# The last stage of a fused graph network kernel: transposed silu, bias and residual as matrix products, roots as powers on GpSimd

### Which function is being tuned?

```python
def _layernorm(h, gamma, beta):            # inside the layer
    mu = jnp.mean(h, axis=-1, keepdims=True)
    var = jnp.mean(jnp.square(h - mu), axis=-1, keepdims=True)
    return (h - mu) * jax.lax.rsqrt(var + EPS) * gamma + beta
...
    out = jnp.zeros((num_nodes, heads, C), h.dtype).at[dst].add(msg)   # heads = 2, C = 128
    return jnp.mean(out, axis=1) + b
...
h = _gat_conv(h, src, dst, gat_w, att_src, att_dst, gat_b, num_nodes, HEADS)
h = _silu(_layernorm(h, ln_gamma, ln_beta))
...
x = _layernorm(x + h)                      # plain, without gamma and beta
```

### What does the change do?

The bias of the layer is put into TensorE's sum as a product with one row (the sum of head 0's weights times twice the bias, which the later scale turns back into the bias). The two heads are joined in VectorE's scaling, which reads ScalarE's half. The roots and reciprocals become one power of -0.5 on GpSimd. ScalarE normalises with scale and bias, TensorE transposes the result, and silu runs with gamma and beta as scale and bias of each partition. TensorE transposes back by a product with the identity and adds the residual in the same bank of PSUM. Both GpSimd additions, VectorE's two passes for gamma and beta, and its reciprocals are gone.

```diff
+        b2 = sbt(ph, "b23", [128, 128])
+        gc = sbt(ph, "gc3", [128, 2])
...
+        hs = sbt(ph, "hs3", [128, 2, 512])
...
         H = [[pst(ph, f"H{h}{k}", [128, 512]) for k in range(2)] for h in range(2)]
-        DN = pst(ph, "DN", [128, 512])
+        HT = [pst(ph, f"HT3{k}", [128, 512]) for k in range(2)]
+        YT = [pst(ph, f"YT{k}", [128, 512]) for k in range(2)]
+        DN = HT[0]
...
-            for k, t in enumerate(("gatb", "gamma", "beta")):
-                e.dma_start(gb[:, k, :], d[t].partition_broadcast(128)).then_inc(w, 16)
+            e.dma_start(b2[32:33, :], d["gatb"].rearrange("(a n) -> a n", a=1)).then_inc(w, 16)
+            for k, t in enumerate(("gamma", "beta")):
+                e.dma_start(gc[:, k:k + 1], d[t].rearrange("(p o) -> p o", o=1),
+                            allow_slow_non_contiguous=True).then_inc(w, 16)
...
-            e.wait_ge(w, 64)
+            e.wait_ge(s_rd, 1)
 
             def mm(g):
                 c, n, nb = cols(g)
                 q = g % 2
                 if g >= 2:
+                    e.wait_ge(s_a, g - 1)
                     e.wait_ge(s_t, g - 1)
-                    e.wait_ge(s_a, g - 1)
+                for h in (1, 0):
+                    for b in range(nb):
+                        cc = slice(c.start + b * 128, c.start + (b + 1) * 128)
+                        m = e.matmul(H[h][q][:, b * 128:(b + 1) * 128], acc[:, 1 + h, cc], gw[:, h * 128:(h + 1) * 128],
+                                     start=True, stop=(h == 1))
+                        if h == 0:
+                            m = e.matmul(H[h][q][:, b * 128:(b + 1) * 128], acc[32:33, 3, cc], b2[32:33, :],
+                                         start=False, stop=True)
+                m.then_inc(s_mm, 1)
+
+            def across(g):
+                nb = cols(g)[2]
+                e.wait_ge(s_z, g + 1)
+                if g >= 2:
+                    e.wait_ge(s_h, g - 1)
                 for b in range(nb):
-                    cc = slice(c.start + b * 128, c.start + (b + 1) * 128)
-                    for h in range(2):
-                        m = e.matmul(H[h][q][:, b * 128:(b + 1) * 128], acc[:, 1 + h, cc], gw[:, h * 128:(h + 1) * 128],
-                                     start=True, stop=True)
-                m.then_inc(s_mm, 1)
-
-            steps(NG, [(0, mm)])
+                    m = e.transpose(HT[g % 2][:, b * 128:(b + 1) * 128], tt[:, g % R, b, :], ident[:, :])
+                m.then_inc(s_ht, 1)
+
+            def back(g):
+                c, n, nb = cols(g)
+                q = g % 2
+                e.wait_ge(s_x[g % R], 16 * (g // R + 1))
+                if g >= 2:
+                    e.wait_ge(s_out, g - 1)
+                e.matmul(YT[q][:, 0:n], ident[:, :], x1[:, g % R, 0:nb, :].rearrange("p b f -> p (b f)"),
+                         start=True, stop=False)
+                e.wait_ge(s_h, g + 1)
+                for b in range(nb):
+                    c = slice(b * 128, (b + 1) * 128)
+                    m = e.matmul(YT[q][:, c], hs[:, q, c], ident[:, :], start=False, stop=(b == nb - 1))
+                m.then_inc(s_y, 1)
+
+            steps(NG, [(0, mm), (2, across), (2, back)])
...
+            e.wait_ge(w, 64)
+            ch(e.tensor_scalar(b2[32:33, :], b2[32:33, :], 2.0, None, ALU.mult))
             ch.raises(s_rd)
...
             def stats(g, k, src):
                 nb, q = cols(g)[2], g % R
                 for b in range(nb):
-                    ch(e.bn_stats(bn[:, b, :], src[:, q, b, :]))
+                    ch(e.bn_stats(bn[:, k, b, :], src(b)))
                 ch.sync()
                 for b in range(nb):
-                    ch(e.bn_aggr(mv[:, k, q, b, :], bn[:, b, :]))
-                ch.sync()
-                ch(e.tensor_scalar(rs[:, k, q, 0:nb], mv[:, k, q, 0:nb, 1], EPS, None, ALU.add))
+                    ch(e.bn_aggr(mv[:, k, q, b, :], bn[:, k, b, :]))
+                ch.sync()
+                ch(e.tensor_scalar(ve[:, k, q, 0:nb], mv[:, k, q, 0:nb, 1], EPS, None, ALU.add))
                 ch.raises(s_f[k])
 
-            def inverse(g, k):
-                nb, q = cols(g)[2], g % R
-                e.wait_ge(s_rs[k], g + 1)
-                ch(e.reciprocal(rs[:, k, q, 0:nb], rs[:, k, q, 0:nb]))
-                ch.sync()
+            def shift(k):
+                def f(g):
+                    nb, q = cols(g)[2], g % R
+                    e.wait_ge(s_rs[k], g + 1)
+                    ch(e.scalar_tensor_tensor(nm[:, k, q, 0:nb], mv[:, k, q, 0:nb, 0], -1.0, rs[:, k, q, 0:nb],
+                                              ALU.mult, ALU.mult))
+                    ch.raises(s_nm[k])
+                return f
 
             def head0(g):
                 nb, q = cols(g)[2], g % R
                 e.wait_ge(s_mm, g + 1)
+                e.wait_ge(s_a, g + 1)
+                if g >= R:
+                    e.wait_ge(s_ht, g - R + 1)
                 for b in range(nb):
                     ch(e.scalar_tensor_tensor(tt[:, q, b, :], H[0][g % 2][:, b * 128:(b + 1) * 128],
-                                              scale(g, 0, b), gb[:, 0, :], ALU.mult, ALU.add))
+                                              scale(g, 0, b), tu[:, q, b, :], ALU.mult, ALU.add))
                 ch.raises(s_t)
-
-            def stats0(g):
-                e.wait_ge(s_p, g + 1)
-                stats(g, 0, tt)
-
-            def norm0(g):
-                nb, q = cols(g)[2], g % R
-                inverse(g, 0)
-                for b in range(nb):
-                    ch(e.scalar_tensor_tensor(tt[:, q, b, :], tt[:, q, b, :], mv[:, 0, q, b, 0:1], gb[:, 1, :],
-                                              ALU.subtract, ALU.mult))
-                ch.sync()
-                for b in range(nb):
-                    ch(e.scalar_tensor_tensor(zz[:, q, b, :], tt[:, q, b, :], rs[:, 0, q, b:b + 1], gb[:, 2, :],
-                                              ALU.mult, ALU.add))
-                ch.raises(s_z)
+                stats(g, 0, lambda b: tt[:, q, b, :])
 
             def stats1(g):
                 e.wait_ge(s_y, g + 1)
                 if g >= R:
                     e.wait_ge(s_out, g - R + 1)
-                stats(g, 1, yy)
-
-            def shift(g):
-                nb, q = cols(g)[2], g % R
-                inverse(g, 1)
-                ch(e.scalar_tensor_tensor(nm[:, q, 0:nb], mv[:, 1, q, 0:nb, 0], -1.0, rs[:, 1, q, 0:nb], ALU.mult, ALU.mult))
-                ch.raises(s_n)
-
-            steps(NG, [(0, head0), (4, shift), (2, norm0), (1, stats0), (3, stats1)])
+                stats(g, 1, lambda b: YT[g % 2][:, b * 128:(b + 1) * 128])
+
+            steps(NG, [(2, shift(0)), (1, head0), (4, shift(1)), (3, stats1)])
...
         @blk.gpsimd
         def _(e):
-            def mean(g):
-                nb, q = cols(g)[2], g % R
-                e.wait_ge(s_t, g + 1)
-                e.wait_ge(s_a, g + 1)
-                e.tensor_tensor(tt[:, q, 0:nb, :], tt[:, q, 0:nb, :], tu[:, q, 0:nb, :], ALU.add).then_inc(s_p, 1)
-
-            def residual(g):
-                nb, q = cols(g)[2], g % R
-                e.wait_ge(s_h, g + 1)
-                e.wait_ge(s_x[q], 16 * (g // R + 1))
-                if g >= R:
-                    e.wait_ge(s_out, g - R + 1)
-                e.tensor_tensor(yy[:, q, 0:nb, :], zz[:, q, 0:nb, :], x1[:, q, 0:nb, :], ALU.add).then_inc(s_y, 1)
-
-            steps(NG, [(0, mean), (2, residual)])
+            e.memset(mh[:, :], -0.5).then_inc(s_mh, 1)
+            e.wait_ge(s_mh, 1)
+
+            def power(k):
+                def f(g):
+                    nb, q = cols(g)[2], g % R
+                    e.wait_ge(s_f[k], g + 1)
+                    if g >= R:
+                        e.wait_ge(s_z if k == 0 else s_out, g - R + 1)
+                    e.tensor_tensor(rs[:, k, q, 0:nb], ve[:, k, q, 0:nb], mh[:, 0:nb], ALU.pow).then_inc(s_rs[k], 1)
+                    e.wait_ge(s_rs[k], g + 1)
+                return f
+
+            steps(NG, [(1, power(0)), (3, power(1))])
 
         @blk.scalar
         def _(e):
             e.wait_ge(s_rd, 1)
+            e.activation(du[0:1, 0:1], gc[0:1, 0:1], ACT.Silu)
 
             def head1(g):
                 nb, q = cols(g)[2], g % R
                 e.wait_ge(s_mm, g + 1)
                 if g >= R:
-                    e.wait_ge(s_p, g - R + 1)
+                    e.wait_ge(s_t, g - R + 1)
                 for b in range(nb):
                     m = e.activation(tu[:, q, b, :], H[1][g % 2][:, b * 128:(b + 1) * 128], ACT.Identity, scale=scale(g, 1, b))
                 m.then_inc(s_a, 1)
 
-            def root(k):
-                def f(g):
-                    nb, q = cols(g)[2], g % R
-                    e.wait_ge(s_f[k], g + 1)
-                    e.activation(rs[:, k, q, 0:nb], rs[:, k, q, 0:nb], ACT.Sqrt).then_inc(s_rs[k], 1)
-                return f
+            def z(g):
+                nb, q = cols(g)[2], g % R
```

(45 more changed lines are left out.)

### Where does the old version spend its time?

One profiled execution on the slowest core, in us unless ns is written; L12 is line 12 of the kernel. 1 busy time (PEld: TensorE's weight loads), 2 busy tenths in 40 slices (PEclk: granted clock), 3 DMA queues, 4 the chain that ended last, 5 costly groups with the idle time before them and its releaser, 6 DMA issues. The chain is left out here.

```text
span 7885.9 us, 180239 instructions
## 1 busy us (share of the span) xinstructions
PE 6029.6 (76%) x44114; PEld 4531.2 (57%) x44114; DVE 4785.2 (61%) x12693; ACT 2855.0 (36%) x6715; POOL 3954.4 (50%) x3976
## 2 busy tenths in 40 slices
PE   3777777777777778785777776688888888888885
PEld 3666666666666666643665654455555555555553
DVE  4566666666666566565555555466666666666667
ACT  1333344333333334322222223334444443443345
POOL 3455555555555555403555551455555555555552
PEclk7899999998989899896887877799999999999997
DMA  5333433333333344331111111112122221221111
GB/s 140 99 106 101 107 107 105 104 103 102 104 104 102 101 105 109 97 93 44 40 41 38 40 37 28 40 39 42 40 42 41 41 41 39 41 41 40 39 39 43
DMA packets 667245, 544.72 MB, mean 69 GB/s; under 512 B 365794, under 2 KB 544171, under 8 KB 666853
## 3 DMA queue, kind: packets, MB, share of 16 engines
q0 software_dynamic: 126336, 262.13, 13.9%
q1 hardware_dynamic: 415050, 163.69, 8.6%
q10 hardware_dynamic: 125724, 117.57, 5.5%
HBM read 517.22 MB, written 25.61 MB: 69 GB/s over the span
## 5 line engine op out<-in xcount | busy, mean ns | idle before, releaser
L559 POOL DMA_INDIRECT G<-Atab,ms x1616 | 1677.2, 1038 | 1571.7 <-DVE EE L585 827.7
L1766 POOL DMA_INDIRECT Gt<-TAB,metat x1632 | 1563.9, 958 | 1349.6 <-issue 505.9
L1256 POOL DMA_INDIRECT Gc<-XS,metac x672 | 646.8, 962 | 564.2 <-PE Sc L1426 306.5
L1923 PE MATMUL SR<-zm,zw 128*128 128x512 bf16 x1632 | 447.6, 399 | 359.9 <-ACT P L1912 301.3
L585 DVE TENSOR_TENSOR EE<-Z,G 128x512 f32<-128x512 f32 x404 | 278.6, 690 | 718.8 <-remote 552.5
L740 PE MATMUL TT<-ident,SN 128*128 128x128 f32 x404 | 136.6, 338 | 684.4 <-ACT SN L681 581.3
L1912 ACT COPY P<-PT 128x512 f32<-128x512 f32 x408 | 239.1, 586 | 1071.6 <-remote 772.0
L663 ACT COPY BS<-BK 128x512 f32<-128x512 f32 x808 | 471.6, 584 | 348.8 <-remote 192.3
L1401 ACT COPY acc<-CP 128x300 f32<-128x300 f32 x630 | 262.1, 428 | 868.7 <-PE CP L1439 448.1
L1439 PE MATMUL CP<-O 128*128 128x300 bf16 x1260 | 328.1, 350 | 307.0 <-issue 133.5
L752 PE MATMUL BK<-ident,ST 128*128 128x128 f32 x3232 | 539.6, 293 | 27.9 <-issue 18.6
(11 more groups left out here) (291 smaller groups left out, 13420.2 us busy)
## 6 DMA issues: line engine op xcount, KB each, us to landing
mm<-MM ACTq DMA_DIRECT2D x404, 256.0 KB
ZR<-in_eft SPq DMA_DIRECT2D x404, 128.0 KB
dstb<-DF SPq DMA_DIRECT2D x404, 128.0 KB
Gt<-TAB,metat POOLq DMA_INDIRECT x1632
G<-Atab,ms POOLq DMA_INDIRECT x1616
ad<-ADT SPq DMA_DIRECT2D x816, 0.2 KB
WB<-Btab SPq DMA_DIRECT2D x404, 32.0 KB
Gc<-XS,metac POOLq DMA_INDIRECT x672
```

Of the source, the lines that this page charges most:

```text
L559: e.indirect_dma_start(G[:, k, s, :], None, Atab, bass.IndirectOffsetOnAxis(ap=ms[:, k, s:s + 1], axis=0)).then_inc(l_g[k], 16)
L1256: e.indirect_dma_start(G[:, k, s, :], None, XS, bass.IndirectOffsetOnAxis(ap=meta[:, k, s:s + 1], axis=0)).then_inc(l_g[k], 16)
L1766: e.indirect_dma_start(G[:, k, s, :], None, TAB, bass.IndirectOffsetOnAxis(ap=meta[:, k, s:s + 1], axis=0)).then_inc(l_g[k], 16)
L1923: e.matmul(bank[:, :], zw[:, :], zm[:, :], start=True, stop=True)
```

### How fast was the old version?

| | |
|---|---|
| median of three runs | 7856.99 us |
| the profiled execution | 7887.81 us, span 7885.9 us |
| the stage: first load issued, end of the span | 7760.4 us, 7885.9 us |
| first product of the stage | 7768.3 us |
| last store issued | 7882.6 us |
| DVE busy from 7763 to 7870 us (107 us) | 92.3 us |
| ACT, PE, POOL busy in the same stretch | 70.3, 39.3, 30.2 us |
| granted TensorE clock in it (1 is 2.4 GHz) | 0.61 |
| granted TensorE clock from 7746 to 7763 us | 0.98 |

### Did it help?

About level: a run takes 0.43% more time than it did.

| | before | after |
|---|---|---|
| median of 31 runs each | 7853.59 us (7788.9 to 7901.1) | 7887.02 us (7830.43 to 7931.91) |
| ratio to the kernel before | | 1.0043, 95% interval 1.0026 to 1.006 |
| span of the profiled execution | 7885.9 us | 7885.7 us |
| last stage, from its first load to the end of the span | 7760.4 to 7885.9: 125.5 us | 7725.9 to 7885.7: 159.8 us |

The change makes the kernel 33 us slower. The two profiled executions happen to have the same span: the stages ahead, which the change doesn't touch, ended 34 us earlier in the one after. So the stage is compared by itself, in one profiled execution of each kernel: it grew by 34.3 us, about the whole difference of the medians (33.4 us).

A forecast was written before the change was run, and what follows sets the result against it. The last stage was taken to be bound by a cycle of TensorE's products, ScalarE's scaling and silu, and the way back: 6.05 us against 8.54, saving 2.5 us on twelve groups, 30 us in all; 7827 us, between 7800 and 7858.

The forecast's parts named there:

- VectorE's passes and ScalarE's table loads go: Last stage: gamma and beta passes, reciprocals and all but one of 27 table loads go, leaving VectorE 4.8 us, ScalarE 4.6.
- TensorE's estimate of 5.5 us: TensorE's work per group: products 3.0 us, four transposes 0.60, residual about 0.9, way back about 1.0.
- The cycle is a group's products, the scaling of head 1, silu, the way back and the next products, 6.05 us: Last stage, per group: 3.0 + 1.13 + 0.63 + 1.0 and about 0.3 us of signalling, against 8.54 before.
- TensorE will be busy over 85% of the time, so the high clock: TensorE in the last stage: high clock expected; a group's products took 2.02 us after short idle, 3.76 after long.
- The other side: the clock stays low, 7880 us: TensorE at the low clock: products double, cycle about 10.1 us, stage grows by 19 us plus start and tail.
- Twelve products take 3.0 us: TensorE, per group: eight products took 2.02 us at the high clock, so twelve make 3.0.
- The start and the shorter tail cancel: Ends of the last stage: effects at start and tail were let cancel, leaving the 30 us saving unchanged.
- The small power on GpSimd: GpSimd, last stage: no measured price; with the lags it counts only at start and tail, unless it takes several us.

### Why was the prediction wrong?

The prediction was 7827 us, 30 us faster, with a range of 7800 to 7858. The kernel came to 7887 us, 33 us slower. The direction was wrong, and the measured time is outside the range. The ratio of 1.0043 lies within the 0.5% to which most of the chance was given, but only because the stage is so small a part of the program.

**The main cause: TensorE waits for a bank of PSUM that ScalarE reads last in its turn.** The sum with the residual has two banks of PSUM, the memory that TensorE writes into. TensorE first puts the residual there, by a product with the identity (the residual product), and then adds silu's result, transposed by four more products (the way back). The residual product of group g needs the bank of group g-2, which the last normalisation reads. That one stands behind silu of group g in ScalarE's list. So each group's time is a closed chain: products with the weights and the bias, scaling of head 1, silu, last normalisation, residual product, way back, next products. TensorE idled 2.8 us in it, and the period was 11.6 us against 8.54 before. Moving the last normalisation ahead of silu, with nothing else changed, gave 7.08 us a group, a stage of 115.0 us in place of 159.8, and 7845.06 us in place of 7887.02. Three banks with the old order gave 7.09 us and 116.4 us. The second group of the slow kernel, which has no bank to wait for, took 7.1 us (from the start of its products to the next).

- *VectorE's passes and ScalarE's table loads go.* Right, and worth little alone. VectorE was busy 30.1 and ScalarE 33.1 of the 81.1 us of seven groups, 4.3 and 4.7 us each, near the estimates of 4.8 and 4.6, and one table load was left, ahead of the groups. VectorE had set the pace before; afterwards it was not on the chain. TensorE's estimate of 5.5 us was short: it was busy 8.8 us a group (61.8 of the 81.1), and 5.1 once both causes were taken away.
- *The cycle is a group's products, the scaling of head 1, silu, the way back and the next products, 6.05 us.* This step failed. It took for granted that the residual product would run beside silu, because nothing in its data waits for silu. What it writes into does. The prediction followed the data and not the buffers: the last normalisation (1.41 us) and the residual product itself (2.05 us) both came into the cycle. With the wait gone, the cycle was as named there: the scaling waited 1.40 us for the products and the way back 0.45 us for silu in each group.
- *TensorE will be busy over 85% of the time, so the high clock.* Wrong, twice. The wait lowered the busy time to 76%, and the clock did not follow the busy time alone. The granted clock was 0.73 in the waiting groups of the slow kernel; after each idle of 2.5 to 2.8 us the residual product took 2.05 us for 1.02 and the way back 1.9 us (1.57 once) for 1.16. With the wait filled by unused products, a group whose filling kept the high clock took 9.33 us: of the 4.5 us lost per group, half is the wait and half the low clock. With the wait kept and the bias product on 128 rows, the residual product took 1.10 us after seven of ten waits, and a group took 9.0 us. And the first three groups' products, busy 22.48 of 22.48 us with the one-row products among them, had a granted clock of 0.50 throughout. The page "TensorE: Matmul & The Clock Gate" of the Trainium skill, in "HAM oscillation — how this bites in real kernels", describes the first half of this for waits for DMA: each wait makes the products after it start cold. The trace of the slow kernel agrees, with ScalarE as what is waited for. With the bias product on 128 rows the trace agrees only in part, since seven of ten products behind the wait were not slowed, and the stretch of 22.48 us has no wait in it.
- *The other side: the clock stays low, 7880 us.* The time was near by luck, for the mechanism was another: the clock was not low for good, it fell once in each group, behind a wait that this reckoning did not have.
- *Twelve products take 3.0 us.* Mis-sized, and the second cause. The eight before took 2.02 us, but four more with a single row made the twelve 4.1 us, since both kinds started 0.41 us apart where they alternate, against 0.22 us among products of 128 rows. With the bias product over all 128 rows, zeros but for the one, the twelve took 2.7 us. With the last normalisation ahead of silu this brought the stage from 115.0 to 90.8 us, in the order of the change from 159.8 to 121.6 (one profiled execution each). That the time lies in the change from one kind to the other, as a drain of the array, was not measured by itself: "TensorEngine Tiling (Array Packing)" of the Trainium skill says under "Key Properties" that "Changing tiling mode (not just tile) drains the TensorE", and a product on one row of partition 32 between products on all rows would fit that.
- *The start and the shorter tail cancel.* Not in the kernel as changed. The three groups ahead of the first way back took 22.5 us at the low clock, and 10.9 us when the bias product had 128 rows. With both causes taken away it held: the stage less 12.5 periods is 18.8 us in the kernel before (125.5 less 12.5 times 8.54) and 19.1 then (90.8 less 12.5 times 5.74).
- *The small power on GpSimd.* It took 1.01 us for a group and root, and it was off the chain but for the tail, where 0.71 us of it stand. The lags hid it, as assumed.

The sum of the prediction was for a stage of about 95 us. With both causes taken away it was 90.8 us and the kernel 7830.85 us, 0.9965 of the kernel before (0.9949 to 0.9981). So the parts of the change together were worth about what was forecast, and two things took it back and more. By the stages, one profiled execution each, the wait alone cost 30.8 us (121.6 with it, 90.8 without), one-row products between products of 128 rows alone 24.2 us (115.0 less 90.8), and both together 14.0 us more than the sum, which goes with the granted clock of the waiting groups: 0.73 with both, 0.89 with the wait alone. That excess is read from the stages alone; the times of the whole kernel are too noisy to show it. With either of the two alone the kernel was level with the one before (ratio 0.9992 with the one-row products alone, interval 0.9971 to 1.0013; 1.0005 with the wait alone, 0.998 to 1.0029). The wait is the larger part by the stages; these two intervals overlap.

### What carries over to other kernels?

When a stage is moved onto another engine, draw the cycle through the buffers as well as through the data: for each tile that is reused, ask who frees it and what stands ahead of that reader in its engine's list. A reader that frees a buffer belongs ahead of work that only fills the next one. And price a bias row by the sequence in which it stands: among products on 128 rows, a product on one row was dearer here (0.41 us) than one padded with zeros (0.22 us).

### What did the runs show of the hardware?

Two things were not expected. A float32 product on one row of the array, put between products on 128 rows, made both kinds start 0.41 us apart in place of 0.22 at the high clock (0.72 in place of 0.43 at the low one); padded with zero rows it took no longer than any product of 128 rows.

And the clock may stay low or fall while the profile shows PE busy without a break. It stayed at 0.50 for 22.48 us of alternating products, in the kernel after and in the one with the last normalisation ahead of silu alike; with 128 rows throughout it rose within the same 72 instructions, in two runs. It also fell in one group of each of the two runs that had alternating products and no wait (residual product 1.77 and 1.67 us), and in the run with the filled wait, in more than half of the groups, between the alternating products and the filling, with PE busy 60.56 of 61.00 us:

```profile
7770.00:7831.00 61.00, 60.56 (x264) 39.04 (x263) 25.68 (x145) 28.28 (x79) 12.09 (x12) 0.89 0.19 52
```

In the kernel without wait and without alternation it was 1.00 from 7729 to 7790 us, with PE busy for only 53.90 of those 61 us. So here the clock went with the kind of products more than with the share of time in which PE counts as busy. Nor does the share of weight loads tell the two apart: 17.09 of 22.48 us at 0.50, 45.28 of 61 us at 1.00. Why is left open: no run tells the rows of the array in use from the gaps between the products.
